# Three of sixteen tiles by one-hot matmuls instead of two, in the last pass of a graph network

**Profile.** How to read it: one execution, slowest core, us unless ns; L and a number is a source line. 1 busy time by engine, 2 the same in 40 slices (tenths; PEclk the granted TensorE clock), 3 DMA queues, 4 the chain that set the end, 5 groups by cost and what they waited for, 6 DMA issues and landing times. The chain is left out here.

```text
span 16755.2 us, 297044 instructions
## 1 busy us (share of the span) xinstructions
PE 13477.0 (80%) x76916; PEld 10094.0 (60%) x76916; DVE 9808.7 (59%) x19803; ACT 8197.6 (49%) x24807; POOL 12025.6 (72%) x12553
## 2 busy tenths in 40 slices
PE   5777777765699999999979999999997677777777
PEld 3555555555466666666657666666664666666664
DVE  7554444443466666666656666666664555555554
ACT  0222222222266666666646666666664555555552
POOL 3777777777677777777757777777774777777772
PEclk7555555555567777677666766767766777777776
DMA  1222222222233333333342333333334222222222
GB/s 43 81 84 86 86 86 86 87 86 86 65 59 77 62 73 77 61 75 77 59 66 53 63 60 56 63 58 58 63 56 62 65 75 70 70 75 75 70 70 40
DMA packets 1974307, 1157.76 MB, mean 69 GB/s; under 512 B 1672562, under 2 KB 1845076, under 8 KB 1967288
## 3 DMA queue, kind: packets, MB, share of 16 engines
q1 hardware_dynamic: 1521964, 637.14, 15.8%
q0 software_dynamic: 452144, 518.19, 15.1%
HBM read 761.53 MB, written 392.54 MB: 69 GB/s over the span
## 5 line engine op out<-in xcount | busy, mean ns | idle before, releaser
L1047 POOL DMA_INDIRECT xs_c<-table,at_c x6464 | 6115.3, 946 | 2132.9 <-issue 1874.1
L1124 PE MATMUL ps<-w_part_c,hid_c 97*128 97x320 bf16 x19392 | 4296.3, 393 | 558.4 <-DVE prod_c L1172 549.3
L646 POOL DMA_INDIRECT rec_sorted<-rec,to x3125 | 3031.8, 970 | 1046.1 <-issue 945.2
L1124 PEld LDWEIGHTS ps<-w_part_c,hid_c 97*128 97x128 bf16 x19392 | 2335.0, 125 | 1963.6 <-DVE prod_c L1172 623.0
L1172 DVE TENSOR_TENSOR prod_c<-ps,xs_c 128x640 f32<-128x640 f32 x3232 | 2527.1, 819 | 1613.5 <-DMA xs_c<-table,at_c 1148.7
L1471 POOL DMA_INDIRECT ys<-table,at x2828 | 2737.0, 968 | 865.8 <-issue 814.4
L1136 PEld LDWEIGHTS ps<-msg_c,owns_c 128*128 128x128 f32 x12928 | 2207.7, 252 | 456.2 <-DVE msg_c L1187 221.5
L1180 DVE TENSOR_REDUCE msg_c<-prod_c 128x40 f32<-128x640 f32 (+1 forms) x3232 | 2479.4, 809 | 0.0
L1136 PE MATMUL ps<-msg_c,owns_c 128*128 128x29 f32 (+1 forms) x12928 | 2135.1, 307 | 195.9 <-DVE msg_c L1187 128.7
L699 PE MATMUL ps<-w1s,attr_t 49*128 49x96 f32 x6250 | 1511.7, 425 | 886.9 <-ACT attr_t L618 883.1
L699 PEld LDWEIGHTS ps<-w1s,attr_t 49*128 49x128 f32 x6250 | 1363.1, 323 | 1284.6 <-ACT attr_t L618 1155.0
(11 more groups left out here) (266 smaller groups left out, 14886.4 us busy)
## 6 DMA issues: line engine op xcount, KB each, us to landing
recs_c<-rec_sorted SPq DMA_DIRECT2D x1616, 170.0 KB
xs_c<-table,at_c POOLq DMA_INDIRECT x6464
in<-in_ea SPq DMA_DIRECT2D x125, 600.0 KB
rec_sorted<-rec,to POOLq DMA_INDIRECT x3125
part<-sums SPq DMA_DIRECT2D x48, 1024.0 KB
sums<-sums_c SPq DMA_DIRECT2D x808, 58.0 KB
ys<-table,at POOLq DMA_INDIRECT x2828
part<-sums SPq DMA_DIRECT2D x48, 928.0 KB
```

Source lines behind the costliest of these rows:

```text
L646: nc.gpsimd.indirect_dma_start(out=rec_rows, out_offset=bass.IndirectOffsetOnAxis(ap=to[:, s, k:k + 1], axis=0), in_=rec[:, s, k, :], in_o ...
L1047: nc.gpsimd.indirect_dma_start(out=xs[:, slot, t, :], out_offset=None, in_=tab_d, in_offset=bass.IndirectOffsetOnAxis(ap=at[:, slot, t:t + ...
L1124: last = nc.tensor.matmul(ps[:, 2 + t, 0:320], hid[:, n[1] % 2, t, part // 2, :], w_part[:, part, :], start=(part == 0), stop=(part == 2))
```

**Starting point.**

| what | before |
|---|---|
| median time, us | 16753.28 |
| the profiled execution, us | 16756.94 (span 16755.2) |
| TensorE matmul busy in the span | 80% |
| TensorE weight load busy | 60% |
| GpSimd busy | 72% |
| VectorE busy | 59% |
| ScalarE busy | 49% |
| gathers of the last pass (L1471) | 2828 |
| granted TensorE clock, mean | 0.669 |

**Reference program.**

```python
row, col = src, dst
x_j = node_features[col]                                   # (400000, 16), a gather
m = jnp.einsum('ei,ej,ijh->eh', x_j, edge_attr_8, W_msg_tp) * norm_msg_tp
m = jax.nn.silu(m)
m = m @ W_msg_lin * norm_lin
agg = jax.ops.segment_sum(m, row, num_segments=n_nodes)
```

**Change tried.**

`OFF` goes from 2 to 3: in each four groups, three last tiles come from TensorE and one from a gather, so that 13 of 16 tiles are gathered instead of 14. All tiles of that path are one third larger (`diag`, `codes`, `ps_w` and so on). `mask` gets two buffers, by batch, and is made one group earlier (five groups ahead); the chain before it (`dst_i`, `code`, `diag`, `codes`) moves one group earlier as well, `code` has four buffers, and the compact records are loaded 14 groups ahead instead of 13. `at`, the gather's indices, has 8 slots instead of 16.

```diff
-OFF = 2
+OFF = 3
...
-        at = sbp("at2", [P, R, GROUP], I32)
+        at = sbp("at2", [P, Y, GROUP], I32)
...
-        code = sbp("code", [P, 2, 2, OFF], F32)
+        code = sbp("code", [P, 4, 2, OFF], F32)
         diag = sbp("diag", [P, OFF, P], FP16)
         codes = sbp("codes", [P, W], FP16)
-        mask = sbp("mask", [P, SETS, W], BF16)
+        mask = sbp("mask", [P, 2, SETS, W], BF16)
...
-            return moved(n, ahead)[1] // 4 % 2
+            return moved(n, ahead)[1] // 4
...
-                if exists(n, 13, G):
-                    slot = moved(n, 13)[1]
-                    if exists(n, -3, G):
-                        sp.wait_ge(at_ready, count(n, -3))
-                        sp.wait_ge(prod_ready, count(n, -3))
-                        sp.wait_ge(owns_ready, count(n, -3))
+                if exists(n, 14, G):
+                    slot = moved(n, 14)[1]
+                    if exists(n, -2, G):
+                        sp.wait_ge(at_ready, count(n, -2))
+                        sp.wait_ge(prod_ready, count(n, -2))
+                        sp.wait_ge(owns_ready, count(n, -2))
                     sp.dma_start(comp[:, slot].rearrange("p t f -> p (t f)"),
-                                 sh.cmp_d[bass.ds(index(n, 13), 1)].rearrange("o p x -> p (o x)"))\
+                                 sh.cmp_d[bass.ds(index(n, 14), 1)].rearrange("o p x -> p (o x)"))\
...
-                            in_offset=bass.IndirectOffsetOnAxis(ap=at[:, slot, t:t + 1], axis=0))\
+                            in_offset=bass.IndirectOffsetOnAxis(ap=at[:, slot % Y, t:t + 1], axis=0))\
...
-                    if exists(n, 6 - R, G):
-                        act.wait_ge(ys_in[slot], used(n, 6 - R, 16 * tiles(slot)))
-                    nc.scalar.activation(at[:, slot], comp[:, slot, :, C_DST], ACT.Copy).then_inc(at_ready, 1)
+                    if exists(n, 6 - Y, G):
+                        before = moved(n, 6 - Y)[1]
+                        act.wait_ge(ys_in[before], used(n, 6 - Y, 16 * tiles(before)))
+                    nc.scalar.activation(at[:, slot % Y], comp[:, slot, :, C_DST], ACT.Copy).then_inc(at_ready, 1)
...
-                if n[1] % 4 == 3:
-                    if exists(n, 9, G):
+                if n[1] % 4 == 2:
+                    if exists(n, 10, G):
                         for j in range(OFF):
-                            act.wait_ge(comp_in[moved(n, 9 + j)[1]], used(n, 9 + j))
-                        if exists(n, 5, G):
-                            act.wait_ge(parts_ready, batch(n, 5) + 1)
-                        nc.scalar.activation(dst_i[:, :], comp[:, batch_slots(n, 9), GROUP - 1, C_DST], ACT.Copy)\
+                            act.wait_ge(comp_in[moved(n, 10 + j)[1]], used(n, 10 + j))
+                        if exists(n, 6, G):
+                            act.wait_ge(parts_ready, batch(n, 6) + 1)
+                        nc.scalar.activation(dst_i[:, :], comp[:, batch_slots(n, 10), GROUP - 1, C_DST], ACT.Copy)\
                           .then_inc(dst_ready, 1)
-                    if exists(n, 5, G):
-                        act.wait_ge(codes_on_pe, batch(n, 5) + 1)
-                        if exists(n, 1, G):
-                            act.wait_ge(mask_ready, batch(n, 1) + 1)
+                    if exists(n, 6, G):
+                        act.wait_ge(codes_on_pe, batch(n, 6) + 1)
+                        if exists(n, 2, G):
+                            act.wait_ge(mask_ready, batch(n, 2) + 1)
                         nc.scalar.activation(codes[:, :], ps_codes, ACT.Copy).then_inc(codes_ready, 1)
-                        if exists(n, 1, G):
-                            act.wait_ge(w_on_pe, batch(n, 1) + 1)
+                        if exists(n, 2, G):
+                            act.wait_ge(w_on_pe, batch(n, 2) + 1)
                         nc.scalar.activation(ea_t[:, :], ps_ea, ACT.Copy).then_inc(ea_ready, 1)
-                if n[1] % 4 == 1 and exists(n, 7, G):
-                    act.wait_ge(code_ready, batch(n, 7) + 1)
-                    if exists(n, 3, G):
-                        act.wait_ge(codes_on_pe, batch(n, 3) + 1)
-                    nc.scalar.activation(ea[:, :, :], comp[:, batch_slots(n, 7), GROUP - 1, C_EA8:C_EA8 + 8], ACT.Copy)
+                if n[1] % 4 == 0 and exists(n, 8, G):
+                    act.wait_ge(code_ready, batch(n, 8) + 1)
+                    if exists(n, 4, G):
+                        act.wait_ge(codes_on_pe, batch(n, 4) + 1)
+                    nc.scalar.activation(ea[:, :, :], comp[:, batch_slots(n, 8), GROUP - 1, C_EA8:C_EA8 + 8], ACT.Copy)
                     for j in range(OFF):
                         last = nc.scalar.activation(diag[:, j, :], sh.ident[:, :], ACT.Copy,
-                                                    scale=code[:, turn(n, 7), 0, j:j + 1])
+                                                    scale=code[:, turn(n, 8), 0, j:j + 1])
...
-                        last = nc.tensor.matmul(ps_rows[:, j, :], mask[:, k, j * P:(j + 1) * P],
+                        last = nc.tensor.matmul(ps_rows[:, j, :], mask[:, turn(n, ahead) % 2, k, j * P:(j + 1) * P],
...
-                if n[1] % 4 == 2 and exists(n, 6, G):
-                    pe.wait_ge(diag_ready, batch(n, 6) + 1)
-                    if exists(n, 2, G):
-                        pe.wait_ge(codes_ready, batch(n, 2) + 1)
-                        pe.wait_ge(ea_ready, batch(n, 2) + 1)
+                if n[1] % 4 == 1 and exists(n, 7, G):
+                    pe.wait_ge(diag_ready, batch(n, 7) + 1)
+                    if exists(n, 3, G):
+                        pe.wait_ge(codes_ready, batch(n, 3) + 1)
+                        pe.wait_ge(ea_ready, batch(n, 3) + 1)
...
-                if n[1] % 4 == 0 and exists(n, 8, G):
-                    done = batch(n, 8) + 1
+                if n[1] % 4 == 3 and exists(n, 9, G):
+                    done = batch(n, 9) + 1
                     dve.wait_ge(dst_ready, done)
-                    if exists(n, 4, G):
-                        dve.wait_ge(code_ready, batch(n, 4) + 1)
+                    if exists(n, 5, G):
+                        dve.wait_ge(code_ready, batch(n, 5) + 1)
...
-                    if exists(n, 0, G):
-                        dve.wait_ge(diag_ready, batch(n, 0) + 1)
-                    nc.vector.tensor_copy(code[:, turn(n, 8)], code_i[:, :, :]).then_inc(code_ready, 1)
-                if n[1] % 4 == 0 and exists(n, 4, G):
-                    dve.wait_ge(codes_ready, batch(n, 4) + 1)
-                    if exists(n, 0, G):
-                        dve.wait_ge(rows_on_pe, batch(n, 0) + 1)
+                    if exists(n, 5, G):
+                        dve.wait_ge(diag_ready, batch(n, 5) + 1)
+                    nc.vector.tensor_copy(code[:, turn(n, 9)], code_i[:, :, :]).then_inc(code_ready, 1)
+                if n[1] % 4 == 3 and exists(n, 5, G):
+                    dve.wait_ge(codes_ready, batch(n, 5) + 1)
+                    if exists(n, -3, G):
+                        dve.wait_ge(rows_on_pe, batch(n, -3) + 1)
                     for k in range(SETS):
-                        last = nc.vector.tensor_scalar(mask[:, k, :], codes[:, :], set_code[:, k:k + 1], None,
-                                                       ALU.is_equal)
+                        last = nc.vector.tensor_scalar(mask[:, turn(n, 5) % 2, k, :], codes[:, :], set_code[:, k:k + 1],
+                                                       None, ALU.is_equal)
```

**Effect.** Faster: a run takes 1.3% less time than it did.

The kernel after took 16554.10 us (median of 4 runs, 16547.02 to 16558.60) against 16764.64 us before (median of 4 runs too): a ratio of 0.9871, 95% interval 0.9859 to 0.9884. That is 210 us less.

What follows compares the result with a forecast made beforehand. The prediction took GpSimd's gathers to bound the last pass: 16753 - 257 = 16496 us, plus 14 us for batches with TensorE late, gave 16510 us, 8 times in 10 between 16480 and 16640 us.

Steps and rivals of the forecast that it cites:

- GpSimd's gathers set the end of the last pass: Last pass: 13 gathers a batch instead of 14 (16.55 against 17.82 us) remove 202 x 1.273 = 257 us.
- TensorE would need 15.7 to 17.0 us a batch: Last pass: TensorE's 12.7 us a batch plus one more tile makes 15.7 to 17.0 us, against 16.55 for gathers.
- the second mask buffer takes away 3.0 us of waiting a batch: TensorE in the last pass: filling it five groups ahead ends the mask wait, 508.7 us in 3000 us.
- denser work finds a higher clock: TensorE in the last pass: work standing closer together should find the clock high more often; no size given.
- the low end: TensorE in the last pass: 15.7 us a batch, the lower figure of its forecast range.
- The dear price of a tile: TensorE in the last pass: a further tile's 24 one-hot matmuls take 3.59 us at a granted clock of 0.50.
- the high end: TensorE in the last pass: 17.0 us a batch, the upper figure of its forecast range.
- VectorE and ScalarE would get some 2 and 1 us a batch more: Last pass: added to VectorE's 9.5 and ScalarE's 10.1 us a batch, both staying below the limit.
- The slower rival: Last pass: TensorE limits, clock 0.73 to 0.65, 19.1 us a batch, end near 17010 us; slower by over 0.2%: chance 0.09.
- 14 us were added for batches in which TensorE is late: Last pass: 14 us put on top of the 16496 us sum for batches with TensorE late.
- The passes ahead would take what they took: Passes before the last: the change acts in the last pass alone, so no term was given for them.
- Eight slots for the indices cost nothing: Gather indices in the last pass: their wait for a gather two groups back is already implied by ScalarE waits; nothing added.

**Why the prediction was right.**

The kernel got faster because GpSimd, which sets the pace of the last pass, has 202 gathers fewer to issue: the pass from its first gather to its last became 228.8 us shorter. The forecast was 16510 us, between 16480 and 16640; measured were 16554 us, and 16535 us when the same kernel was run again. The direction, the cause and the range held; the middle was 25 to 44 us too low. Of that, 11 us lie in the starting point: the sum began from 16753 us, the median of three runs, and with a fourth run the kernel before is at 16764.64 us.

- **GpSimd's gathers set the end of the last pass, and 202 of them fewer are worth 202 x 1.273 = 257 us.** Right, and the main cause. The pass became 228.8 us shorter, 239.0 us in the repeated run. When one useless gather a batch was put back beside the three TensorE tiles, the kernel took 16793.8 us, 1.0016 of the kernel before (1.0007 to 1.0026): with the number of gathers restored the gain was gone. With two tiles but all the other parts of the change it took 16759.3 us, 0.9996 of before (0.9986 to 1.0005): the second mask buffer, the earlier chain and the shorter list of indices gain nothing by themselves.
- **TensorE would need 15.7 to 17.0 us a batch, close to the new 16.55, but keep up, because the second mask buffer takes away 3.0 us of waiting a batch and denser work finds a higher clock.** Right that it keeps up, and with more room than forecast. The wait for the mask went from 508.7 us in 3000 to none, the mean granted clock in 400 us of the pass from 0.73 to 0.83, and TensorE was busy 14.9 us of a 16.68 us batch, less than the low end. Two steps of this were not as told. The dear price of a tile, 3.59 us, was read as the price at a clock of 0.50, but that block ran its last part at 1.00; one at 0.50 throughout took 4.37 us in the same trace, which by the forecast's own sum makes the high end 17.8 us. And what left the room was the clock, for which the forecast gave no number: if all of TensorE's work scaled with it, the 14.9 us would be 14.9 x 0.83 / 0.73 = 16.9 us at the clock of before (an estimate), no less than the batch. The buffer alone did not raise it: with two tiles and the second buffer it stayed at 0.73, with the third tile and 14 gathers it was 0.79. That the change's buffers were needed was shown by putting three tiles on the kernel before, with one mask buffer and the mask made later: 17305.8 us, 1.0324 of before (1.0307 to 1.0341), with VectorE waiting 9.6 us a batch for the rows and GpSimd held up behind it.
- **VectorE and ScalarE would get some 2 and 1 us a batch more and stay below.** They stayed below, with less: VectorE went from 9.5 to 10.5 us a batch, ScalarE from 10.1 to 10.3.
- **The slower rival, TensorE as the limit at a falling clock.** It did not come; the clock rose. It would have come about by another way than the one named: not by the clock, but by a ring of waits around one mask buffer, had the second one and the earlier mask been left out.
- **14 us were added for batches in which TensorE is late.** The wrong term: the wrong cause and too small. GpSimd waited no more than before for others (34 us in 3000 us of the pass, against 40). What was missed is that a gather doesn't have a fixed price. Its mean went from 968 to 979 ns (975 in the repeated run), 18 to 29 us over 2626 gathers. The traces put all of that to gathers that begin while VectorE already runs the multiplication with the gathered rows or a compare of the mask; both became dearer in sum (25.3 to 43.1 us, and 12.0 to 19.1 us). With seven of the eight compares left out, the compares' share fell to 1.4 us, but the multiplications' rose to 56.0 us and the mean gather stayed at 976 ns. So the lengthening depends on how the two engines fall in step, and the forecast had no term for it.
- **The passes ahead would take what they took.** Not in the first profile: the last pass began 22.7 us later, with the untouched gathers of the pass before it at 949 instead of 946 ns. In the repeated run it was 7.8 us later and they took 946 ns. The two sets of four runs of one program lie 19 us apart in their medians, so about that much of the miss can't be put to the change. What made those gathers longer in the first set stays open.
- **Eight slots for the indices cost nothing.** Borne out as far as the runs go: with two tiles and the eight slots the time was that of before, and GpSimd waited for its indices 17 us in 3000 (8 before, 33 after).

**What to carry to other kernels.**

Where one engine issues without a break, the price of an item is its pitch, busy time plus issue gap, and removing items pays that pitch each, if the ring of the others still turns faster than the new batch. So for each buffer that the added work goes through, add up writer and reader around it: a buffer that looked idle enough at one load (a wait that cost nothing) becomes the limit at the next, and here the single mask buffer, with the mask made late, turned a gain of 1.3% into a loss of 3.2%. An idle wait taken off an engine that isn't the bottleneck gains nothing by itself: here it moved to that engine's next wait.

**What was not expected of the hardware.**

A gather issued by GpSimd took 955 ns, but where VectorE had begun a multiplication of two SBUF operands 50 to 100 ns ahead of it, 1341 ns in the mean; one that began 150 to 200 ns behind the multiplication took some 1214 ns, one near its end 955 ns again. Where the multiplication began less than 30 ns ahead of the gather it took 955 ns in the trace after, with one exception in 74, and so it did where the multiplication began behind the gather. Over a pass this, with a smaller share from the compares, made mean gathers of 961 to 980 ns out of the same instruction.
